# Cosine attention: the key and value projections of the next batch, back to back on TensorE

## The chip, the cores and the metric

The kernel runs on the 8 cores of one Trainium2 chip. Each core computes its own share of the output, and there is no exchange between them. The metric is the device time of the slowest core in microseconds (us). PE is TensorE, PEld its weight loads, DVE is VectorE, ACT is ScalarE, POOL is GpSimd, SP the queue that only issues transfers here.

## The reference, cut to what matters

The program is four layers of gated cross attention and feed-forward over 64 batches of 128 tokens with 128 features; the context of a batch has 77 tokens. The change lies in the attention of the second layer (L1), a cosine attention without a softmax, with an MLP behind it:

```python
Qn = _layernorm(Q, ln1_g, ln1_b)
Kn = _layernorm(K, ln1_g, ln1_b)      # K = V = ctx_1024
Vn = _layernorm(V, ln1_g, ln1_b)
q = _split_heads(Qn @ wq, B, Nq)      # 16 heads of 64: 1024 columns
k = _split_heads(Kn @ wk, B, Nk)
v = _split_heads(Vn @ wv, B, Nk)
attn = jnp.einsum('bhqd,bhkd->bhqk', _l2norm(q), _l2norm(k))
out = jnp.einsum('bhqk,bhkd->bhqd', attn, v)
x = Q + out.transpose(0, 2, 1, 3).reshape(B, Nq, INNER) @ wo + bo
h = jax.nn.gelu(_layernorm(x, ln2_g, ln2_b) @ w1 + b1, approximate=False)
return x + h @ w2 + b2
```

Since there is no softmax, the kernel multiplies keys by values first, head by head (64 x 64), sends the product through wo, and multiplies the queries by the result.

## The kernel before, in words

The stage `xattn1` is the class `CosineAttention`. Every core runs it over all 64 batches, as 16 groups of T = 4 batches (the next layer needs a maximum over all of them). Each engine has an in-order program written out by hand; there is no planner. What follows is the body for batch b of a group, which also makes the projections of batch b + 1 (`ahead`; behind the last batch that is batch 0 of the next group).

On PE, `body` (L1633 to L1661) issues, in this order:

- `project(*ahead, "k")`: six matmuls of 512 columns (L1556 to L1558) of the normalized context into PSUM slot 0;
- `attend` of batch b - 1: eight 128x128 products of transposed queries and matrix (L1604), called *attention product* below. It waits for `qts`, ACT's copy of the turned queries;
- `key_value(g, b)`: sixteen 64x64 products of values and keys (L1570) into slot 1;
- at b = 2, `mlp(g.prev(), 4)`: the last up-projection of the previous group's MLP (L1622), into bank `misc`;
- `project(*ahead, "v")`: six matmuls (the same lines) into slot 2;
- at b = 1, `mlp(g.prev(), 0)`: four transposes of the normalized sums (L1614); at b = 2, `context(g.next())`: four transposes of the next group's context (L1523) into the same bank `misc`;
- `through_wo(g, b)`: sixteen products with wo (L1585). It waits for `atb`, ACT's copy of the key-value products, and for `kc`, ACT's copy of the next keys;
- `project(*ahead, "q")`, six matmuls into slot 1; at b = 2, `queries_input(g.next())`, four transposes (L1531);
- `turn_queries(g, b)`: eight transposes (L1594) into slot 2; it waits for `vs`, DVE's scaled values of batch b + 1;
- at b = 1 the up-projections 1 to 3 of the MLP stand between these steps, and at b = 3 its down-projection (L1629) ends the body. That waits for ACT's gelu (L1743).

The bank `misc` is shared: `context` starts with

```python
wait(pe, s["QnT"], N)
wait(pe, s["hs"], (N - 1) * f.mc)
```

where N is the number of the next group, so it waits until ACT has read every up-projection of the previous group's MLP out of that bank (`hs`, L1739).

ACT's body (from L1745) goes, for each b: squares of the next keys (L1696), copy of them (`kc`, L1705), copy of the key-value products (`atb`, L1728), square roots (L1716), the MLP's and the context's copies (L1735, L1739, L1684), squares of the next queries (L1700), copy of the turned queries (`qts`, L1722), copy of the next queries (L1710), square roots, and at b = 3 the gelu of the previous group ahead of the squares of the queries. DVE's goes: at b = 1 the normalization of the previous group's sums (`norm_sums`, L1941); sums of squares (L1893), inverse norms (L1896, L1900), values times inverse norms (`vs`, L1908), copy of the matrix (`ms`, L1916); then the same for queries, and at b = 2 the split of the next inputs into two parts (L1884, L1886). POOL scales the queries (L1824).

Of the kernel before, what the change touches and what calls it, by code (L numbers as in the profile page):

```python
# [47 lines left out]
def wait(eng, sem, value):  # L48

    if value > 0:  # L50
        eng.wait_ge(sem, value)
# [1397 lines left out]
class CosineAttention:  # L1449
# [62 lines left out]
    def pe(f, pe):  # L1512
# [4 lines left out]
        def context(g):  # L1517
            N = g.n
            wait(pe, s["QnT"], N)
            wait(pe, s["hs"], (N - 1) * f.mc)  # L1520
            pe.wait_ge(s["cn"], N + 1)
            for t in range(T):
                last = pe.transpose(misc[:, t * S:(t + 1) * S], f.cn[:, t, :], k.ident[0:S, 0:S])  # L1523
            last.then_inc(s["cT"], 1)

        def queries_input(g):
            N = g.n
            pe.wait_ge(s["cnT"], N + 1)
            pe.wait_ge(s["q2"], N + 1)
            for t in range(T):  # L1530
                last = pe.transpose(misc[:, t * P:(t + 1) * P], f.Q2[:, t, :], k.ident[:])  # L1531
            last.then_inc(k.s_xT, 1)

        def project(g, b, what):
            m = g.n * T + b
            if what == "q":
                if b == 0:
                    pe.wait_ge(s["parts"], 4 * g.n + 5)
                wait(pe, s["atb"], m)
                parts, own, w, out, done = f.q_parts[g.u], slice(b * P, (b + 1) * P), 0, f.slot(1), s["q"]  # L1540
            else:
                if b == 0:
                    pe.wait_ge(s["parts"], 4 * g.n + 3)
                parts, own = f.c_parts[g.u], slice(b * S, (b + 1) * S)
                if what == "k":
                    wait(pe, s["kc"], m)
                    wait(pe, s["ms"], m - 1)
                    w, out, done = 1, f.slot(0, S), s["k"]
                else:
                    wait(pe, s["vs"], m)  # L1550
                    wait(pe, s["qts"], m - 1)
                    w, out, done = 2, f.slot(2, S), s["v"]
            (high, low), (w_high, w_low) = parts, f.w_parts
            for j in range(0, f.inner, 512):
                bank, cols = out[:, j:j + 512], slice(w * f.inner + j, w * f.inner + j + 512)
                pe.matmul(bank, high[:, own], w_high[:, cols], start=True, stop=False)  # L1556
                pe.matmul(bank, high[:, own], w_low[:, cols], start=False, stop=False)  # L1557
                last = pe.matmul(bank, low[:, own], w_high[:, cols], start=False, stop=True)  # L1558
            last.then_inc(done, 1)

        def key_value(g, b):
            m = g.n * T + b
            pe.wait_ge(s["kc"], m + 1)
            pe.wait_ge(s["vs"], m + 1)
            pe.wait_ge(s["qc"], m + 1)
            for i in range(HALF):
                for rows in range(2):
                    h = rows * HALF + i
                    c = slice(h * f.hd, (h + 1) * f.hd)
                    last = pe.matmul(f.slot(1)[rows * f.hd:(rows + 1) * f.hd, i * f.hd:(i + 1) * f.hd],  # L1570
                                     f.vs[b % 2][:, c], f.kc[b % 2][:, c], start=True, stop=True)
            last.then_inc(s["at"], 1)

        def through_wo(g, b, more):
            m = g.n * T + b
            pe.wait_ge(s["atb"], m + 1)
            if more:
                pe.wait_ge(s["kc"], m + 2)
            for i in range(HALF):
                p, half = divmod(i, f.per_pair)  # L1580
                q = slice(half * f.hd, (half + 1) * f.hd)
                for rows in range(2):
                    v = slice(rows * f.hd, (rows + 1) * f.hd)
                    out = f.slot(0)[q, rows * 512 + p * P:rows * 512 + (p + 1) * P]
                    last = pe.matmul(out, f.atb[b % 2][v, i, :], f.wo[v, i, :], start=True, stop=True)  # L1585
            last.then_inc(s["mm"], 1)

        def turn_queries(g, b, more):
            m = g.n * T + b
            if more:  # L1590
                pe.wait_ge(s["vs"], m + 2)
            pe.wait_ge(s["qn"], m + 1)
            for p in pairs:
                last = pe.transpose(f.slot(2)[:, p * P:(p + 1) * P], f.qn[b % 2][:, p * P:(p + 1) * P], k.ident[:])  # L1594
            last.then_inc(s["qt"], 1)

        def attend(g, b):
            m = g.n * T + b
            if b == 0:
                wait(pe, s["x2"], 2 * g.n - 1)  # L1600
            pe.wait_ge(s["ms"], m + 1)
            pe.wait_ge(s["qts"], m + 1)
            for p in pairs:
                last = pe.matmul(k.bank(f.O)[:, b * P:(b + 1) * P], f.qts[:, p, :], f.ms[:, p, :],  # L1604
                                 start=(p == 0), stop=(p == f.pairs - 1))
            last.then_inc(s["out"], 1)

        def mlp(g, step):
            N = g.n
            if step == 0:  # L1610
                pe.wait_ge(s["xn2"], N + 1)
                wait(pe, s["fin"], N)
                for t in range(T):
                    last = pe.transpose(misc[:, t * P:(t + 1) * P], f.xn2[:, t, :], k.ident[:])  # L1614
                last.then_inc(s["xT2"], 1)
            elif step <= f.mc:
                c = step - 1
                if c == 0:
                    pe.wait_ge(s["xT2s"], N + 1)
                else:  # L1620
                    pe.wait_ge(s["hs"], N * f.mc + c)
                pe.matmul(misc, f.w1[:, c, :], f.xT2, start=True, stop=True).then_inc(s["h"], 1)  # L1622
            else:
                pe.wait_ge(s["gelu"], N + 1)
                ahead = min(2, g.count - 1 - N)
                pe.wait_ge(s["QnT"], N + 1 + ahead)
                for c in range(f.mc):
                    for t in range(T):
                        last = pe.matmul(misc[:, t * P:(t + 1) * P], f.h[:, c, t * P:(t + 1) * P], f.w2[:, c, :],  # L1629
                                         start=(c == 0 and t == 0), stop=(c == f.mc - 1), skip_group_check=True)  # L1630
                last.then_inc(s["y"], 1)

        def body(g, has_prev, has_next):  # L1633
            for b in range(T):
                ahead = (g, b + 1) if b < T - 1 else (g.next(), 0)
                more = b < T - 1 or has_next
                if more:
                    project(*ahead, "k")
                if b > 0:
                    attend(g, b - 1)  # L1640
                elif has_prev:
                    attend(g.prev(), T - 1)
                key_value(g, b)
                if b == 2 and has_prev:
                    mlp(g.prev(), 4)
                if more:
                    project(*ahead, "v")
                if b == 1 and has_prev:
                    mlp(g.prev(), 0)
                if b == 2 and has_next:  # L1650
                    context(g.next())
                through_wo(g, b, more)
                if b == 1 and has_prev:
                    mlp(g.prev(), 1)
                if more:
                    project(*ahead, "q")
                if b == 1 and has_prev:
                    mlp(g.prev(), 2)
                if b == 2 and has_next:
                    queries_input(g.next())  # L1660
                turn_queries(g, b, more)  # L1661
                if b in (1, 3) and has_prev:
                    mlp(g.prev(), 3 if b == 1 else 5)
# [6 lines left out]
        for what in ("k", "v", "q"):  # L1670
            project(k.first(f.stage), 0, what)
        k.over_groups(f.stage, body)
        attend(k.last(f.stage), T - 1)
        for step in range(f.mc + 2):
# [1022 lines left out]
```

## Time and profile before

| | us |
|---|---|
| median of 3 runs | 2236.25 |
| the 3 runs | 2235.45 to 2238.3 |
| the profiled execution, its own time | 2237.98 |
| its span, core 4, the slowest | 2236.2 |
| the spans of the eight cores | 2214.8 to 2236.2 |
| busy in the span: PE, PEld | 1980.3, 1459.0 |
| busy in the span: DVE, ACT, POOL | 1549.4, 1056.8, 442.9 |

The profile is of one execution, on core 4. Busy time is the union of an engine's instructions. Matmuls are pipelined, so a row's duration is longer than the step from one start to the next; where the order of work is read below, it is by starts.

### The profile page before, as it was taken

To read this page: it belongs to the slowest core of one execution; us is meant where nothing else is said; L and a number is where in the kernel's file an instruction comes from. 1 tells how busy PE (TensorE), PEld (TensorE's weight loads), DVE (VectorE), ACT (ScalarE), POOL (GpSimd) and SP (SyncE) were. 2 spreads that over 40 slices of the span, in tenths; PEclk is the share of its full clock that TensorE was granted. 3 is DMA by queue.
4 is the path that set the end of the run, shared out by engine and by line. 5 is a ranking of instruction groups with operands and counts; after the bars stand their busy time and mean duration, and the time that the engine had idled before them with its cause. 6 is when DMAs were issued, how large, how long until landed. Compare 5 with 4: busy or idle time off the path is not lost.

```text
span 2236.2 us, 48345 instructions; the slowest of 8 cores (2214.8 to 2236.2 us)
## 1 busy us (share of the span) xinstructions
PE 1980.3 (89%) x19652; PEld 1459.0 (65%) x19652; DVE 1549.4 (69%) x3905; ACT 1056.8 (47%) x1598; POOL 442.9 (20%) x506
## 2 busy tenths in 40 slices
PE   5999999699999997999999999999973768678699
PEld 3666666577777775777777777777742335455498
DVE  3777776577767766877777777777738768657544
ACT  2555555333333333666666666666641534324321
POOL 2122121000000002222223222223212016213100
PEclk9999999699999998999999999999985876585599
DMA  6000000000000000000000000000000000000100
GB/s 192 9 8 11 8 8 6 23 1 1 1 1 1 1 1 9 6 6 4 4 5 4 4 4 7 4 4 1 2 1 38 0 17 1 19 12 1 38 1 10
DMA packets 15399, 26.71 MB, mean 12 GB/s; under 512 B 4677, under 2 KB 10676, under 8 KB 14668
## 3 DMA queue, kind: packets, MB, share of 16 engines
q1 hardware_dynamic: 14084, 23.27, 3.4%
q8 instruction: 157, 2.57, 0.5%
q14 instruction: 62, 0.51, 0.1%
q10 hardware_dynamic: 1096, 0.37, 0.1%
HBM read 23.10 MB, written 0.52 MB: 11 GB/s over the span
## 4 chain that ended last, share of the span: by engine, by line
PE 47%; DVE 20%; ACT 7%; issue 4%; POOL 1%; DMA 0%; DVEq 0%; SPq 0%; POOLq 0%; ACTq 0%
PE psum L1211 8%; PE psum L1188 3%; PE psum L1189 3%; PE psum L1190 3%; PE psum L1622 3%; DVE sb_arena L1893 3%; PE psum L2338 3%; PE psum L1203 2%; PE psum L789 2%; PE psum L1556 2%; DVE sb_arena L1941 2%; PE psum L1604 2%; PE psum L1558 2%; PE psum L1557 2%; PE psum L2057 2%
## 5 line engine op out<-in xcount | busy, mean ns | idle before, releaser
L1824 POOL TENSOR_TENSOR sb_arena<-sb_arena 128x1024 f32<-128x1024 f32 x64 | 122.5, 1915 | 485.9 <-DVE sb_arena L1900 485.9
L1262 ACT ACTIVATE sb_arena<-psum 128x512 f32<-128x512 f32 x160 | 95.5, 598 | 226.0 <-PE psum L1190 224.2
L229 POOL TENSOR_TENSOR sb_ln_ve<-sb_ln_mom,sb_eps 128x4 f32<-128x4 f32 x72 | 14.4, 200 | 888.3 <-DVE sb_ln_mom L223 888.3
L1893 DVE TENSOR_REDUCE sb_arena<-sb_arena 77x16 f32<-77x1024 f32 (+1 forms) x128 | 154.7, 1208 | 50.6 <-ACT sb_arena L1700 30.9
L1556 PE MATMUL psum<-sb_rounded 128*77 128x512 f32 (+1 forms) x384 | 181.8, 473 | 5.6 <-DVE sb_rounded L1886 3.9
L1211 PE MATMUL psum<-sb_f_down,sb_arena 128*128 128x128 f32 x1280 | 183.5, 287 | 0.0
L1211 PEld LDWEIGHTS psum<-sb_f_down,sb_arena 128*128 128x128 f32 x1280 | 156.6, 192 | 33.3 <-issue 31.9
L1388 DVE TENSOR_TENSOR sb_arena<-sb_arena,psum 128x512 f32<-128x512 f32 x144 | 98.8, 686 | 114.8 <-PE psum L1190 68.1
L527 ACT ACTIVATE sb_arena<-psum 77x1024 f32<-77x1024 f32 x128 | 130.8, 1022 | 92.2 <-PE psum L414 92.2
L1557 PE MATMUL psum<-sb_rounded 128*77 128x512 f32 (+1 forms) x384 | 152.0, 396 | 0.0
L1558 PE MATMUL psum<-sb_rounded 128*77 128x512 f32 (+1 forms) x384 | 151.9, 396 | 0.0
L1188 PE MATMUL psum<-sb_rounded 128*128 128x512 f32 x320 | 140.4, 439 | 0.0
L1604 PEld LDWEIGHTS psum<-sb_arena 128*128 128x128 f32 x1024 | 122.5, 191 | 16.2 <-issue 10.4
L1604 PE MATMUL psum<-sb_arena 128*128 128x128 f32 x1024 | 126.1, 276 | 2.5 <-ACT sb_arena L1722 1.2
L1190 PE MATMUL psum<-sb_rounded 128*128 128x512 f32 x320 | 127.7, 399 | 0.0
L1189 PE MATMUL psum<-sb_rounded 128*128 128x512 f32 x320 | 127.6, 399 | 0.0
L612 DVE TENSOR_REDUCE sb_arena<-psum 128x8 f32<-128x616 f32 x128 | 101.3, 792 | 32.1 <-PE psum L394 32.1
L245 PE MATMUL psum<-sb_ident,sb_arena 128*128 128x128 f32 x224 | 46.8, 346 | 80.4 <-DVE sb_arena L237 66.7
L237 DVE TENSOR_SCALAR sb_arena<-sb_x,sb_ln_mom,sb_ln_rstd 128x128 f32<-128x128 f32 x288 | 105.1, 449 | 13.5 <-POOL sb_ln_rstd L231 13.5
L394 PE MATMUL psum<-sb_arena 32*128 32x308 f32 x512 | 103.8, 480 | 5.4 <-DVE sb_arena L612 5.4
L1700 ACT ACTIVATE sb_arena<-psum 128x1024 f32<-128x1024 f32 x64 | 65.4, 1022 | 82.8 <-PE psum L1558 82.8
L1392 DVE TENSOR_TENSOR sb_arena<-sb_arena,psum 128x512 f32<-128x512 f32 x144 | 98.9, 687 | 5.0
(293 smaller groups left out, 4615.3 us busy)
## 6 DMA issues: line engine op xcount, KB each, us to landing
sb_arena<-in_ctx_T_dram SPq DMA_DIRECT2D x20, 154.0 KB, 2.4
sb_arena<-in_ctx_tok_dram SPq DMA_DIRECT2D x16, 154.0 KB
sb_x<-in_x_dram SPq DMA_DIRECT2D x2, 1216.0 KB, 19.3
sb_x_wide<-in_f_w_dram SPq DMA_DIRECT2D x1, 2048.0 KB, 8.2
sb_arena<-in_f_w_dram SPq DMA_DIRECT2D x4, 512.0 KB, 6.9
sb_x<-in_x_dram SPq DMA_DIRECT2D x1, 1152.0 KB, 14.5
sb_f_down<-in_f_down_dram SPq DMA_DIRECT2D x1, 576.0 KB
sb_arena<-in_f_gate_dram SPq DMA_DIRECT2D x1, 576.0 KB, 3.5
```

Of the source, the lines that this page charges most:

```text
L237: last = dve.tensor_scalar(xn[g.u][:, t, :], g.tile(k.x, t), k.mom[g.u][:, t, 0:1], k.rstd[g.u][:, t:t + 1], ALU.subtract, ALU.mult)
L527: act.activation(a.pT[m % 2][:, 2 * hf:2 * hf + 2, :], k.psum[0:S, a.ST[2 * hf]:a.ST[2 * hf] + 2, :], ACT.Exp).then_inc(s["exp"], 1)
L1188: pe.matmul(out, high, f.xh[g.u], start=True, stop=False)
L1189: pe.matmul(out, high, f.xl[g.u], start=False, stop=False)
L1190: return pe.matmul(out, low, f.xh[g.u], start=False, stop=True)
L1211: last = pe.matmul(k.bank(f.Y)[:, t * P:(t + 1) * P], f.h[c % f.ring][:, t * P:(t + 1) * P], w.down[:, c, :], start=(c == 0 and t == 0), s ...
L1556: pe.matmul(bank, high[:, own], w_high[:, cols], start=True, stop=False)
L1557: pe.matmul(bank, high[:, own], w_low[:, cols], start=False, stop=False)
L1558: last = pe.matmul(bank, low[:, own], w_high[:, cols], start=False, stop=True)
L1604: last = pe.matmul(k.bank(f.O)[:, b * P:(b + 1) * P], f.qts[:, p, :], f.ms[:, p, :], start=(p == 0), stop=(p == f.pairs - 1))
L1824: pool.tensor_tensor(q, q, f.inv[1].unsqueeze(2).broadcast_to([P, HEADS, f.hd]), ALU.mult).then_inc(s["qn"], 1)
L1893: dve.tensor_reduce(f.ss[j][0:n], f.sq[j][0:n].rearrange("p (h d) -> p h d", h=HEADS), AX, ALU.add).then_inc(s["ss" + e], 1)
```

## The change

The projection of the next values moves ahead of the attention product of the batch before, directly behind the projection of the next keys. Nothing is added or removed, no buffer, semaphore or transfer changes, and no other engine's program changes.

```diff
--- before.py
+++ after.py
@@ -1636,6 +1636,7 @@
                 more = b < T - 1 or has_next
                 if more:
                     project(*ahead, "k")
+                    project(*ahead, "v")
                 if b > 0:
                     attend(g, b - 1)
                 elif has_prev:
@@ -1643,8 +1644,6 @@
                 key_value(g, b)
                 if b == 2 and has_prev:
                     mlp(g.prev(), 4)
-                if more:
-                    project(*ahead, "v")
                 if b == 1 and has_prev:
                     mlp(g.prev(), 0)
                 if b == 2 and has_next:
```

What moves, on PE, in the middle groups. L1556 to L1558 with 77 rows are a projection of keys or values, L1604 the attention product, L1570 the key-value products. First batch b = 2 before, where the MLP's last up-projection (L1622) and the transposes of the next context (L1523) stand:

```order
L1604 MATMUL psum<-sb_arena 128x128 [waits x1_qts,x1_ms]
L1604 MATMUL psum<-sb_arena 128x128 x7
L1570 MATMUL psum<-sb_arena 64x64 [waits x1_qc,x1_vs,x1_kc]
L1570 MATMUL psum<-sb_arena 64x64 x15
L1622 MATMUL psum<-sb_arena,sb_x_w 128x512 [waits x1_hs]
L1556 MATMUL psum<-sb_rounded 77x512 [waits x1_qts,x1_vs]
L1557 MATMUL psum<-sb_rounded 77x512
L1558 MATMUL psum<-sb_rounded 77x512
L1556 MATMUL psum<-sb_rounded 77x512
L1557 MATMUL psum<-sb_rounded 77x512
L1558 MATMUL psum<-sb_rounded 77x512
L1523 MATMUL psum<-sb_ident,sb_arena 128x77 [waits x1_cn,x1_hs,x1_QnT]
```

and the same batch with the change:

```order
L1556 MATMUL psum<-sb_rounded 77x512 [waits x1_qts,x1_vs]
L1557 MATMUL psum<-sb_rounded 77x512
L1558 MATMUL psum<-sb_rounded 77x512
L1556 MATMUL psum<-sb_rounded 77x512
L1557 MATMUL psum<-sb_rounded 77x512
L1558 MATMUL psum<-sb_rounded 77x512
L1604 MATMUL psum<-sb_arena 128x128 [waits x1_qts,x1_ms]
L1604 MATMUL psum<-sb_arena 128x128 x7
L1570 MATMUL psum<-sb_arena 64x64 [waits x1_qc,x1_vs,x1_kc]
L1570 MATMUL psum<-sb_arena 64x64 x15
L1622 MATMUL psum<-sb_arena,sb_x_w 128x512 [waits x1_hs]
L1523 MATMUL psum<-sb_ident,sb_arena 128x77 [waits x1_cn,x1_hs,x1_QnT]
```

The six matmuls of the values have left the place between the up-projection and the transposes; the transposes, which wait for `x1_hs`, now follow it directly. The moved projection waits, as before, for `x1_qts` and `x1_vs`.

Batch b = 3 of the same group, before (the key-value products, the values, the product with wo):

```order
L1570 MATMUL psum<-sb_arena 64x64 [waits x1_qc,x1_vs,x1_kc]
L1570 MATMUL psum<-sb_arena 64x64 x15
L1556 MATMUL psum<-sb_rounded 77x512 [waits x1_qts,x1_vs,x1_parts]
L1557 MATMUL psum<-sb_rounded 77x512
L1558 MATMUL psum<-sb_rounded 77x512
L1556 MATMUL psum<-sb_rounded 77x512
L1557 MATMUL psum<-sb_rounded 77x512
L1558 MATMUL psum<-sb_rounded 77x512
L1585 MATMUL psum<-sb_x_wide,sb_arena 64x128 [waits x1_kc,x1_atb]
L1585 MATMUL psum<-sb_x_wide,sb_arena 64x128 x15
```

and with the change:

```order
L1604 MATMUL psum<-sb_arena 128x128 [waits x1_qts,x1_ms]
L1604 MATMUL psum<-sb_arena 128x128 x7
L1570 MATMUL psum<-sb_arena 64x64 [waits x1_qc,x1_vs,x1_kc]
L1570 MATMUL psum<-sb_arena 64x64 x15
L1585 MATMUL psum<-sb_x_wide,sb_arena 64x128 [waits x1_kc,x1_atb]
L1585 MATMUL psum<-sb_x_wide,sb_arena 64x128 x15
```

Here nothing stands between the key-value products and the product with wo, which waits for ACT's copy of them (`x1_atb`). At b = 0 the order is the same; at b = 1 the transposes L1614 stand between the two.

## Rows read from the trace of the kernel before

**Rows 1.** Busy time by engine in the body of the stage: PE, PEld, DVE, ACT, POOL, granted clock, DMA

```profile
897.00:1657.00 760.00, 728.52 (x7452) 556.22 (x7450) 576.92 (x1262) 486.09 (x650) 205.40 (x205) 1.00 0.02 4
```

**Rows 2.** Timeline of batch 2: start, us, engine, line, x merged, [idle before, releaser]

```profile
1050.11 1.15 PE L1570 MATMUL psum<-sb_arena 77*64 77x64 f32 x32
...
1051.19 1.12 PE L1622 MATMUL psum<-sb_arena,sb_x_w 128*128 128x512 f32 x2
...
1052.35 0.69 ACT L1739 ACTIVATE sb_arena<-psum,sb_x_b 128x512 f32<-128x512 f32 x1 [0.35 <-PE psum L1622]
1053.55 0.43 PE L1523 MATMUL psum<-sb_ident,sb_arena 77*128 77x77 f32 x4
...
1053.76 1.22 DVE L1908 TENSOR_TENSOR sb_arena<-psum,sb_arena 77x1024 f32<-77x1024 f32 x1 [1.26 <-PE psum L1558]
...
1053.91 1.10 PE L1585 MATMUL psum<-sb_x_wide,sb_arena 64*64 64x128 f32 x32
```

**Rows 3.** Timeline of PE in batch 1: an up-projection, and the next that waits for ACT's copy

```profile
1044.02 1.02 PE L1622 MATMUL psum<-sb_arena,sb_x_w 128*128 128x512 f32 x2
...
1045.88 1.12 PE L1622 MATMUL psum<-sb_arena,sb_x_w 128*128 128x512 f32 x2
```

**Rows 4.** The chain of work that ended last, batches 2 and 3: start, us, engine, line

```profile
1052.32 0.23 PE psum L1556
...
1053.72 0.27 PE psum L1523 x4
...
1056.65 0.46 ACT sb_arena L1700
...
1061.09 2.28 DVE sb_rounded L1886
...
1064.76 1.28 ACT L1743
```

**Rows 5.** Timeline of PE in the last batch of the stage, where nothing is projected

```profile
1646.01 1.15 PE L1570 MATMUL psum<-sb_arena 77*64 77x64 f32 x32
...
1647.86 1.10 PE L1585 MATMUL psum<-sb_x_wide,sb_arena 64*64 64x128 f32 x32 [0.70 <-ACT sb_arena L1728]
```

**Rows 6.** Timeline of PE in batch 3 of a middle group

```profile
1061.36 1.15 PE L1570 MATMUL psum<-sb_arena 77*64 77x64 f32 x32
...
1063.97 1.10 PE L1585 MATMUL psum<-sb_x_wide,sb_arena 64*64 64x128 f32 x32
...
1068.02 3.84 PE L1629 MATMUL psum<-sb_x_w,sb_arena 128*128 128x128 f32 x32 [0.33 <-ACT sb_arena L1743]
```

**Rows 7.** Timeline of batch 3 of the one group that differs

```profile
1453.18 0.69 DVE L1886 TENSOR_TENSOR sb_rounded<-sb_arena,sb_rounded 128x512 fp32r<-128x512 f32 x1
...
1453.31 2.32 POOL L1824 TENSOR_TENSOR sb_arena<-sb_arena 128x1024 f32<-128x1024 f32 x1 [10.47 <-DVE sb_arena L1900]
...
1456.07 1.10 PE L1585 MATMUL psum<-sb_x_wide,sb_arena 64*64 64x128 f32 x32
...
1459.49 3.74 PE L1629 MATMUL psum<-sb_x_w,sb_arena 128*128 128x128 f32 x32
```

**Rows 8.** Timeline of PE in batch 0 of a middle group, to the first matmul of batch 1

```profile
1025.98 1.15 PE L1570 MATMUL psum<-sb_arena 77*64 77x64 f32 x32
...
1028.60 1.10 PE L1585 MATMUL psum<-sb_x_wide,sb_arena 64*64 64x128 f32 x32
...
1032.57 0.43 PE L1556 MATMUL psum<-sb_rounded 128*77 128x512 f32 x1
```

**Rows 9.** The same of batch 0 of the last group

```profile
1615.57 1.10 PE L1585 MATMUL psum<-sb_x_wide,sb_arena 64*64 64x128 f32 x32
...
1618.90 0.48 PE L1556 MATMUL psum<-sb_rounded 128*77 128x512 f32 x1
```

**Rows 10.** Timeline of batch 1 of a middle group

```profile
1038.14 0.58 ACT L1728 ACTIVATE sb_arena<-psum 128x512 f32<-128x512 f32 x1
...
1039.62 0.66 PE L1614 MATMUL psum<-sb_ident,sb_arena 128*128 128x128 f32 x4 [1.07 <-DVE sb_arena L1941]
```

## The prediction

> **What bounds the kernel now.** I read the stage's busy times first, then the timeline of one group engine by engine, then the chain of waits through it. In the body of the stage PE is busy 728.52 of 760 us at a granted clock of 1.00 (2.4 GHz) [rows 1]: the 31.5 us that it sits idle are all that a better order on PE could win there, and an order that opens new idle time is paid in full unless an old wait swallows it. A middle group lasts 49.0 us (L1585 of batch 3 at 1063.97 [rows 6] and, eight groups on, at 1456.07 [rows 7]: 392.10 / 8); 14 of the 16 groups (those with a group before and one behind) look alike, except that one has a shorter batch 3 [rows 7]. The chain through such a group is on PE from batch 1 to the query projection of batch 2, passes at 1056.65 to ACT's squares, then over DVE's split of the inputs (2.28 us) and ACT's table load for the gelu [rows 4]. The reader is to see in it that batch 2 has no slack (each step begins where the one before ends), while in batches 3, 0 and 1 PE waits for others: for the gelu ahead of L1629 [rows 6], and 1.07 us for DVE's L1941 ahead of L1614 [rows 10].
>
> **The change, part by part.** Every matmul stays; 63 value projections of six matmuls each come earlier. One projection takes from 1052.32 to 1053.72, 1.40 us [rows 4].
>
> *The new place.* The projection now asks for `qts`, which the attention product behind it asked for anyway, and for `vs` of the current batch, which the turning of queries ahead of it has waited for. So the first wait changes its holder and the second is always over: 0. What is queued behind it, attention product and key-value products, comes 1.40 us later in all cases; who waits for them is ACT's L1728, and behind that on ACT the square roots of the keys.
>
> *The old place, batch 2.* The projection stood between the last up-projection and the transposes of the next context. They share one PSUM bank, and the transposes wait until ACT has copied the up-projection out. Before, that copy ended at 1052.35 + 0.69 = 1053.04, and the transposes started at 1053.55 behind the projection [rows 2]: hidden, with half a microsecond to spare. Now nothing covers it. The price of up-projection, copy and release is in batch 1, where the next user of the bank waits in just this way: 1044.02 to 1045.88, 1.86 us [rows 3]. Before, up-projection plus projection took 1053.55 - 1051.19 = 2.36 us [rows 2]. The up-projection now starts 1.40 us later and the transposes 1.86 us behind it: 1.40 + 1.86 - 2.36 = 0.90 us later than before. The product with wo follows 0.36 us behind, as before; ACT's copy that it needs lets it go 1.85 us after the key-value products began [rows 5], and the transposes start only 1.08 + 1.86 = 2.94 us after that, so this copy is no wait. This part is on the chain, so 14 x 0.90 = 12.6 us. Bounds for one: 0 if the copy were through at once, 1.40 us if all of the time that the projection filled stood empty; a gain is excluded, since nothing on the chain gets shorter. The row is of the same instruction, the same bank and the same group, so I take it as it stands, give or take 0.05.
>
> A rule bears on this. In the trace PE stood still 1.07 us ahead of L1614 although the product with wo behind it had its copy since 1038.14 + 0.58 = 1038.72 [rows 10]. The Trainium skill says the same (TensorE: Matmul & The Clock Gate, Step-by-step: what each phase is for): only weight loads are pulled ahead, matmuls stay in program order. By that rule the ready product with wo cannot fill the new wait, and the trace agrees; if it could, this part would cost 0 instead of 12.6 us.
>
> *The old place, batches 3 and 0.* The projection covered ACT's copy of the key-value products. Without it, key-value products to product with wo take 1647.86 - 1646.01 = 1.85 us, as in the last batch of the stage [rows 5], instead of projection time on top of them: from 2.61 [rows 6] and 2.62 us [rows 8] to 1.40 + 1.85 = 3.25 us, 0.64 us more each. Is it swallowed? Batch 3: the product with wo comes at 1063.97 + 0.64 = 1064.61; from there to the down-projection PE alone needs 1459.49 - 1456.07 = 3.42 us [rows 7], so PE is there at 1068.03, and the gelu lets it go at 1068.02 anyway [rows 6]: 0.01 us. Batch 0: 1028.60 + 0.63 = 1029.23, and PE alone needs 1618.90 - 1615.57 = 3.33 us to the next keys [rows 9]: 1032.56 against 1032.57 [rows 8]: 0. Both fit to the hundredth, with no reserve; if the cover is gone, each costs 0.64 us. What is late next in batch 0, ACT's copies of the queries of batch 1, is behind DVE's sums, which do not wait for PE there.
>
> *The old place, batch 1.* L1614 follows the key-value products instead of the projection. PE reaches it at the same time, and waits for DVE as before [rows 10]: 0. ACT's copy is 1.85 - 1.08 = 0.77 us behind the end of the key-value products, inside that 1.07 us.
>
> *DVE.* In batch 2 L1908 waited 1.26 us for the values [rows 2] and will not any more. But the inverse norms it also needs are now later: their square roots stand on ACT behind the copy of the key-value products, 1.40 us late. And the next on DVE, the copy of the matrix, waits for the product with wo: 0.
>
> *The first and the last group* lack the waits of a neighbour (no gelu, or no next context), so the 0.64 us are not swallowed in about three of their batches (1 and 3 of the first, 0 of the last): 3 x 0.64 = 1.9 us, an estimate [rows 5, 6]; 0 to 3.2 us.
>
> Sum: 12.6 + 1.9 = 14.5 us more. The profiled execution took 2237.98 us by its own time, 1.7 us above the median; it would become 2252.5, and the median of runs 2236.25 + 14.5 = **2250.8 us**, +0.65%.
>
> **The rivals.**
>
> *A, nothing swallows the 0.64 us.* 28 more of them (batches 0 and 3 of 14 groups): 17.9 us more, 2268.7. It decides as soon as PE's own work behind the product with wo is longer than 3.42 or 3.33 us. For: the fit has no reserve. Against: each of the two waits is seen in the rows and is for an engine that PE does not feed in between. Part of it can come.
>
> *B, no change that can be told.* The wait in batch 2 comes, and the group gives it back where PE waits for L1941 or the gelu; only the edges remain: 2236.25 + 1.9 = 2238. For: 1.07 and 0.33 us of such waits per group. Against: both end chains over ACT and DVE that start at the query projection of batch 2, so they move with it [rows 4].
>
> *C, faster: early values shorten the chain.* If in batch 2 the square roots were not late, DVE would scale the values 1.26 us earlier in 14 groups, and if all behind it followed: 2236.25 - 14 x 1.26 = 2218.6. It decides if the transposes find the bank free and if DVE's copy of the matrix does not wait for PE. The first is against what batch 1 shows [rows 3], the second against the order of the program.
>
> *D, POOL and DVE change places.* In one group DVE's L1886 took 0.69 us, beginning at 1453.18, ahead of POOL's L1824 at 1453.31, which took 2.32 [rows 7]; in the others it took 2.28 [rows 4]. If the new times made DVE the first also in batch 1, L1941 would be early and the 1.07 us wait of 15 groups would go: 2250.8 - 15 x 1.07 = 2234.8, no change to tell. Against: one DVE instruction releases both, and its distance to them does not change. The Trainium skill has the rule (SBUF — State Buffer, Who interferes with whom): of a GpSimd instruction and a VectorE one that needs the shared ports, the first to issue holds them and the other is blocked.
>
> That the change does not do what it says is excluded by the order of the instructions.
>
> **How the numbers follow.** Forecast 0.70, A 0.14, B 0.09, C 0.04, D 0.03. The forecast's own spread is 2248 (0.85 us a group, no edges) to 2254 (0.95 and 3.2 at the edges), give or take 2 for the runs. The range reaches down to 2244, halfway to B, and up to 2262, past halfway to A. A measurement of this kernel can tell about 0.2%, 4.5 us, from no change: slower is forecast and A, 0.84; same is B and D, 0.12; faster is C, 0.04.
>
> **What would show it.** Right: L1523 in 14 groups idle about 0.9 us and released by ACT's L1739; L1585 released by L1728 with some 0.7 us idle in batches 0 and 3, but L1629 right behind the gelu; L1908 no longer released by PE; a group of 49.9 us; granted clock 1.00 in the stage. Wrong: a group of 51 us (A), of 49.0 (B) or less (C), or L1941 at half its length (D).

## The result, and the profile after

| | before | changed |
|---|---|---|
| median of all 6 runs, us | 2235.85 | 2254.36 |
| median without slow runs, us | 2235.45 | 2252.17 |
| ratio of the times, 95% interval | | 1.0077 [1.0057, 1.0097] |
| span of the slowest core in its profile, us | 2236.2 (core 4) | 2256.6 (core 1) |
| the attention stage, median of 8 cores, us | 809.3 | 827.05 |
| a middle group of the stage, us | 49.0 | 50.0 |

The second row, every ratio and all medians further on leave out runs in a slower state, in which the cores of one die show a lower clock: 2425.65 us of the changed kernel, and 2263.11 us of the one before. By that row the kernel became 16.7 us slower. The stage is taken on each core from the first start of L1523 to the last start of L1629. On the eight cores it grew by 16.7 to 18.4 us, so nearly all of the loss lies there. Spans of whole cores are no measure for it: within the kernel before alone they differ by 21.4 us (2214.8 to 2236.2), at mean clocks of 0.926 and 0.914, while its stage takes 809.1 to 810.2 us on all eight. The rows of core 4, before and then changed (one line and engine: shortest, median and longest duration in ns, first and last start):

```profile
L1523 PE MATMUL psum<-sb_ident,sb_arena x64: 227/229/362, 874.0 to 1591.7; 77*128 77x77 f32 x64
L1629 PE MATMUL psum<-sb_x_w,sb_arena x512: 275/275/582, 970.0 to 1684.1; 128*128 128x128 f32 x171
```

```profile
L1523 PE MATMUL psum<-sb_ident,sb_arena x64: 230/230/361, 869.7 to 1604.3; 77*128 77x77 f32 x64
L1629 PE MATMUL psum<-sb_x_w,sb_arena x512: 274/275/582, 968.3 to 1696.5; 128*128 128x128 f32 x171
```

1684.1 - 874.0 = 810.1 us became 1696.5 - 869.7 = 826.8 us. In the changed kernel all lines behind L1638 up to L1646 lie elsewhere, and those behind have one less: L1738 is L1739 of before, L1727 is L1728, L1742 is L1743. The rows below are of its slowest core, core 1.

Busy time in the same stretch as [rows 1] (same columns):

```profile
897.00:1657.00 760.00, 703.33 (x7249) 547.30 (x7248) 570.87 (x1252) 478.99 (x640) 203.47 (x204) 1.00 0.01 4
```

PE is now idle 56.7 of 760 us instead of 31.5, at the same clock of 1.00 (2.4 GHz). Who PE waited for in it (us in total, times, longest), before:

```profile
PE psum L1614 <- DVE sb_arena L1941: 14.9, 15, 1.1
PE psum L1629 <- ACT sb_arena L1743: 5.4, 14, 1.1
PE psum L1622 <- ACT sb_arena L1735: 5.2, 15, 0.3
...
PE psum L1585 <- ACT sb_arena L1728: 0.7, 1, 0.7
```

and changed:

```profile
PE psum L1585 <- ACT sb_arena L1727: 21.9, 32, 0.7
PE psum L1614 <- DVE sb_arena L1940: 16.8, 15, 1.2
PE psum L1523 <- issue: 11.6, 14, 0.8
PE psum L1622 <- ACT sb_arena L1734: 5.2, 15, 0.4
```

Two waits are new: the product with wo (L1585) waits 32 times instead of once for ACT's copy of the key-value products, and the transposes of the next context (L1523) wait 14 times, once a group. One is gone, that of the down-projection (L1629) for the gelu. "Issue" hides the releaser there; the timeline of batch 2, which answers to [rows 2], shows it:

```profile
1057.55 1.15 PE L1570 MATMUL psum<-sb_arena 77*64 77x64 f32 x32
...
1058.63 1.12 PE L1622 MATMUL psum<-sb_arena,sb_x_w 128*128 128x512 f32 x2
1058.75 0.60 ACT L1727 ACTIVATE sb_arena<-psum 128x512 f32<-128x512 f32 x1 [2.12 <-PE psum L1570]
1059.80 0.69 ACT L1738 ACTIVATE sb_arena<-psum,sb_x_b 128x512 f32<-128x512 f32 x1 [0.35 <-PE psum L1622]
1060.03 1.22 DVE L1907 TENSOR_TENSOR sb_arena<-psum,sb_arena 77x1024 f32<-77x1024 f32 x1
...
1060.59 0.46 PE L1523 MATMUL psum<-sb_ident,sb_arena 77*128 77x77 f32 x4 [0.83 <-issue]
...
1060.97 1.10 PE L1585 MATMUL psum<-sb_x_wide,sb_arena 64*64 64x128 f32 x32
...
1062.14 1.23 DVE L1915 COPY sb_arena<-psum 128x1024 f32<-128x1024 f32 x1 [0.90 <-PE psum L1585]
```

ACT's copy of the up-projection ends at 1059.80 + 0.69 = 1060.49, and the transposes start 0.10 us behind it. From up-projection to transposes it is now 1.96 us with nothing in between, against 2.36 with the projection in between. The row that the 1.86 us were taken from, batch 1 before, has its copy 1045.14 - 1044.02 = 1.12 us behind the up-projection, here it is 1059.80 - 1058.63 = 1.17:

```profile
1045.14 0.68 ACT L1739 ACTIVATE sb_arena<-psum,sb_x_b 128x512 f32<-128x512 f32 x1
```

PE stands idle 0.83 us ahead of the transposes. DVE no longer waits for the values (L1907), but then waits 0.90 us for the product with wo (L1915): its early start is worth nothing.

Batch 3, which answers to [rows 6]:

```profile
1069.77 1.15 PE L1570 MATMUL psum<-sb_arena 77*64 77x64 f32 x32
...
1071.61 1.10 PE L1585 MATMUL psum<-sb_x_wide,sb_arena 64*64 64x128 f32 x32 [0.70 <-ACT sb_arena L1727]
...
1073.12 1.91 ACT L1742 ACTIVATE sb_arena<-sb_arena 128x2048 f32<-128x2048 f32 x1
...
1075.09 3.17 PE L1629 MATMUL psum<-sb_x_w,sb_arena 128*128 128x128 f32 x26
```

From key-value products to product with wo it is 1.84 us. The down-projection starts 1075.09 - 1071.61 = 3.48 us behind that product, 0.06 us behind the gelu's end at 1075.03: both arrive together, and the wait has moved from the gelu to ACT's copy. Batch 0 to the keys of batch 1, as in [rows 8]:

```profile
1083.42 1.15 PE L1570 MATMUL psum<-sb_arena 77*64 77x64 f32 x32
...
1085.27 1.10 PE L1585 MATMUL psum<-sb_x_wide,sb_arena 64*64 64x128 f32 x32 [0.70 <-ACT sb_arena L1727]
...
1088.63 0.43 PE L1556 MATMUL psum<-sb_rounded 128*77 128x512 f32 x1
```

1088.63 - 1085.27 = 3.36 us against 3.97 before: what the product with wo lost, PE's wait behind it gave back. Before, PE's next keys (1032.57) came behind DVE's copy of the matrix (L1916), which ended at 1031.21 + 1.21 = 1032.42.

### The profile page after: what moved, and what is told of

Same layout as the page of the kernel before. It is cut to its first block, busy times and chain, and to the rows that moved or that the text cites. A ratio compares the mean times of both kernels' runs of the same rounds, so it can differ in the third digit from the quotient of the medians.

```text
span 2256.6 us, 48345 instructions; the slowest of 8 cores (2233.6 to 2256.6 us)
## 1 busy us (share of the span) xinstructions
PE 1977.7 (88%) x19652; PEld 1467.6 (65%) x19652; DVE 1548.2 (69%) x3905; ACT 1057.9 (47%) x1598; POOL 442.8 (20%) x506
## 4 chain that ended last, share of the span: by engine, by line
PE 49%; DVE 19%; ACT 7%; issue 4%; POOL 1%; DMA 1%; DVEq 0%; SPq 0%; POOLq 0%; ACTq 0%
PE psum L1211 7%; PE psum L1188 3%; PE psum L1190 3%; PE psum L1189 3%; PE psum L1622 3%; PE psum L2337 3%; DVE sb_arena L1892 3%; PE psum L1604 2%; PE psum L1556 2%; PE psum L1203 2%; PE psum L789 2%; PE psum L1558 2%; PE psum L1557 2%; DVE sb_arena L1940 2%; PE psum L2056 2%
## 5 line engine op out<-in xcount | busy, mean ns | idle before, releaser
L1556 PE MATMUL psum<-sb_rounded 128*77 128x512 f32 (+1 forms) x384 | 174.2, 454 | 5.1 <-DVE sb_rounded L1885 3.9
L1388 DVE TENSOR_TENSOR sb_arena<-sb_arena,psum 128x512 f32<-128x512 f32 x144 | 98.8, 686 | 115.7 <-PE psum L1190 69.0
L1558 PE MATMUL psum<-sb_rounded 128*77 128x512 f32 (+1 forms) x384 | 152.4, 397 | 0.0
L1557 PE MATMUL psum<-sb_rounded 128*77 128x512 f32 (+1 forms) x384 | 152.3, 397 | 0.0
L1604 PEld LDWEIGHTS psum<-sb_arena 128*128 128x128 f32 x1024 | 124.0, 191 | 9.4 <-issue 1.5
L1604 PE MATMUL psum<-sb_arena 128*128 128x128 f32 x1024 | 124.6, 275 | 1.2 <-ACT sb_arena L1721 1.2
L1895 DVE TENSOR_SCALAR sb_arena<-sb_arena 77x16 f32<-77x16 f32 (+1 forms) x128 | 22.2, 173 | 120.4 <-ACT sb_arena L1715 120.4
```

## The experiments

Every run has the stage time as above (median of 8 cores) and the length of a middle group (from one L1523 to the next). The ratio is to the kernel before, timed on the same chip. Three of the intervals hold 1.0000 (third, fifth and eighth row); there the times do not tell the kernels apart from the one before, but the stage does: within one kernel the stages of the eight cores lie within 1.7 us. Stage and group are read from one profiled execution of each kernel.

| kernel | median us | ratio, 95% interval | stage us | group us |
|---|---|---|---|---|
| before | 2235.45 | | 809.3 | 49.0 |
| changed | 2252.17 | 1.0077 [1.0057, 1.0097] | 827.05 | 50.0 |
| moved in batches 0, 1, 3 | 2238.81 | 1.0005 [0.9982, 1.0027] | 812.65 | 49.0 |
| moved in batch 2 alone | 2250.33 | 1.0068 [1.0053, 1.0082] | 824.1 | 50.0 |
| changed, context behind wo | 2238.65 | 1.0012 [0.9992, 1.0032] | 812.7 | 49.0 |
| before, one DVE move | 2218.92 | 0.9928 [0.9912, 0.9944] | 795.15 | 47.9 |
| before, both DVE moves | 2197.30 | 0.9836 [0.9815, 0.9856] | 771.2 | 46.2 |
| changed, both DVE moves | 2233.09 | 0.9994 [0.9960, 1.0028] | 804.65 | 48.4 |
| batches 0, 1, 3 and both DVE moves | 2215.53 | 0.9911 [0.9893, 0.9928] | 789.95 | 47.4 |
| batch 2 alone and both DVE moves | 2214.49 | 0.9907 [0.9892, 0.9923] | 785.6 | 47.2 |

**1. The change without batch 2.**

```diff
                     project(*ahead, "k")
-                    project(*ahead, "v")
+                    if b != 2:
+                        project(*ahead, "v")
...
                     mlp(g.prev(), 4)
+                if more and b == 2:
+                    project(*ahead, "v")
```

> The value projection is moved in batches 0, 1 and 3 of a group, and stays at its old place in batch 2. If the cost of the change is the uncovered copy out of the shared bank in batch 2, a middle group takes 49.0 to 49.1 us as before, L1523 is no longer idle ahead, and only the edge groups cost: 2 to 4 us over the kernel before (2238 to 2240). L1585 still waits 0.7 us for ACT in batches 0 and 3. If those waits are not swallowed (rival A), a group takes 50.3 us and the time is 2255 or more.

Measured: 2238.81 us, a group of 49.0 us, the stage 3.35 us longer. L1585 still waits for ACT 31 times between 897 and 1650 us, 21.6 us in all, and that is swallowed in all middle groups but one (see below). Rival A is out for this kernel.

**2. The change in batch 2 alone.** The same edit with the two conditions exchanged.

> The value projection is moved in batch 2 alone. If batch 2 carries the cost, a middle group takes 50.0 us as with the whole change and the time is 14 to 15 us above the kernel before (2250 to 2251). If the cost needs the moves of batches 0 and 3, the group is at 49.0 to 49.3 us and the time within 5 us of before.

Measured: 2250.33 us, a group of 50.0 us, the stage 14.8 us longer. One move of four carries most of the loss; the two halves add to 3.35 + 14.8 = 18.15 us of stage, against 17.75 for the whole.

**3. The whole change with a cover for the copy.**

```diff
-                if b == 2 and has_next:
-                    context(g.next())
                 through_wo(g, b, more)
+                if b == 2 and has_next:
+                    context(g.next())
```

> The whole change, and in batch 2 the product with wo stands ahead of the transposes of the next context, so that it covers ACT's copy out of the bank. The theory of the uncovered copy: up-projection and product with wo take some 2.1 us, the copy needs 1.95, so L1523 waits for nothing, the group is back at 49.0 to 49.1 us and the time at 2238 to 2241. If the key-value work that comes 1.40 us later were the cause instead (ACT's late square roots, DVE's late values), nothing comes back: 50.0 us a group, 2254.

Measured: 2238.65 us, a group of 49.0 us, the stage 3.4 us longer. Its timeline in batch 2:

```profile
1062.64 1.15 PE L1570 MATMUL psum<-sb_arena 77*64 77x64 f32 x32
1063.72 1.12 PE L1622 MATMUL psum<-sb_arena,sb_x_w 128*128 128x512 f32 x2
1064.78 1.10 PE L1585 MATMUL psum<-sb_x_wide,sb_arena 64*64 64x128 f32 x32
1065.82 0.49 PE L1523 MATMUL psum<-sb_ident,sb_arena 77*128 77x77 f32 x4
```

The product with wo fills the time of the copy, and nothing waits: the transposes start 2.10 us behind the up-projection, with no idle time recorded. ACT's square roots are as late as in the changed kernel (they stand behind its copy of the key-value products), and that costs nothing. This settles the cause in batch 2: it is the bank's copy that lost its cover, not the 1.40 us by which key-value products and square roots come later.

**4. What does the swallowing, first half.** In the kernel before, the waits that swallow are for chains over DVE, and on those DVE meets POOL. POOL's instruction and DVE's L1886 in batch 3 of a middle group, in the kernel before:

```profile
1060.91 1.90 POOL L1824 TENSOR_TENSOR sb_arena<-sb_arena 128x1024 f32<-128x1024 f32 x1 [10.18 <-DVE sb_arena L1900]
1061.09 2.28 DVE L1886 TENSOR_TENSOR sb_rounded<-sb_arena,sb_rounded 128x512 fp32r<-128x512 f32 x1
```

DVE's L1941 in batch 1, and POOL's instruction beside it:

```profile
1036.83 2.73 DVE L1941 TENSOR_SCALAR sb_arena<-sb_arena 128x128 f32<-128x128 f32 x4
```

```profile
1037.06 1.90 POOL L1824 TENSOR_TENSOR sb_arena<-sb_arena 128x1024 f32<-128x1024 f32 x1 [0.63 <-DVE sb_arena L1900]
```

The edit, in DVE's program: `inverse_norms` runs `between()` behind its sum of squares and ahead of the wait for ACT's square root, and `parts(g.next(), "q")` of batch 2 is done there.

```diff
+            between()
             dve.wait_ge(s["n" + e], m + 1)
...
+                def between():
+                    if b == 2 and has_next:
+                        parts(g.next(), "q")
                 if more:
-                    inverse_norms(*ahead, "q")
-                if b == 2 and has_next:
-                    parts(g.next(), "q")
+                    inverse_norms(*ahead, "q", between)
```

> The kernel before, with DVE's split of the next queries (L1884, L1886) moved from behind the inverse norms of the queries to ahead of the square root's arrival, where DVE stands idle 1.37 us and POOL is idle too. If POOL holds DVE's second instruction up for 1.6 us in 14 of 15 groups, L1886 takes 0.7 us in all of them and each group shortens as the one exceptional group did, by 1.1 us: 16 us less, 2220. If DVE's split is not on the path, no change.

Measured: 2218.92 us, a group of 47.9 us. L1629 no longer waits for the gelu in any middle group; L1614 still waits up to 1.1 us for DVE.

**5. Both halves.** In addition `norm_sums(g.prev())` goes from the start of batch 1 into `between()` of batch 0.

```diff
-                if b == 1 and has_prev:
-                    norm_sums(g.prev())
...
+                    if b == 0 and has_prev:
+                        norm_sums(g.prev())
```

> The kernel before, with both DVE pieces that meet POOL's scaling of the queries moved ahead of the inverse norms: the split in batch 2 and the normalization of the sums (L1941) in batch 0. If the 1.07 us that PE waits in batch 1 are due to L1941 held up behind POOL, that wait goes too: a group of 46.8 to 47.0 us, 30 to 33 us less than before, about 2204.

Measured: 2197.30 us, a group of 46.2 us, a larger gain than expected: L1622's wait for ACT, 0.34 us a group, is gone with the 1.07 us of L1614. In the kernel before, ACT's square roots ahead of that copy had waited for a DVE instruction behind L1941. DVE's two pieces there (in this kernel L1941 is L1942), and the busy times of the stage's body:

```profile
1051.69 0.69 DVE L1886 TENSOR_TENSOR sb_rounded<-sb_arena,sb_rounded 128x512 fp32r<-128x512 f32 x1
...
1076.74 1.11 DVE L1942 TENSOR_SCALAR sb_arena<-sb_arena 128x128 f32<-128x128 f32 x4 [0.29 <-POOL sb_arena L1818]
```

```profile
897.00:1600.00 703.00, 701.67 (x7268) 546.15 (x7268) 532.23 (x1253) 476.93 (x641) 202.92 (x204) 1.00 0.02 5
```

Ahead of POOL's instruction the four L1942 take 1.11 us instead of 2.73, and L1886 0.69 instead of 2.28. PE is busy 701.67 of 703 us, and the list of its waits in that stretch is empty.

**6. The change on top of that.**

> The changed kernel with the same two DVE moves. With less waiting for DVE and the gelu, nothing is left to swallow the 0.64 us of batches 0 and 3, while the 1.0 us of batch 2 stays: a group 2.0 to 2.3 us longer than in the kernel before with the same two moves (49 us), a difference of 30 to 35 us between the two, against 17.7 between the kernels of this case; about 2236. If the 0.64 us are hidden by something else than these waits, the difference stays at 17 to 19 us, about 2222.

Measured: 2233.09 us, a group of 48.4 us; the stage is 804.65 - 771.2 = 33.45 us longer than with the value projection at its old place, against 17.75 us without the DVE moves. The same change costs almost twice as much once PE has no other waits that the profile lists.

**7 and 8. The same, taken apart.** Run 1 and run 2 with both DVE moves.

> The value projection moved in batches 0, 1 and 3 only, with both DVE moves. By the theory that the 0.64 us of batches 0 and 3 were only swallowed by waits for DVE and the gelu, which the DVE moves took away, a group takes 46.2 + 2 x 0.64 = 47.5 us, some 20 us more than the kernel before with the DVE moves (2218). If batches 0 and 3 cost nothing by themselves, 46.2 us and 2198.

> The value projection moved in batch 2 only, with both DVE moves. Batch 2 had no slack before, so its cost is the same here: a group of 46.2 + 1.0 = 47.2 us, some 14 us more than the kernel before with the DVE moves (2212).

Measured: groups of 47.41 and 47.22 us against 46.21, so 1.20 and 1.01 us, together 2.21; the kernel of run 6 has 48.42 - 46.21 = 2.21. Batch 2 costs 1.0 us with and without the DVE moves. The other three batches cost 1.20 us with them and nothing without. That is not two times 0.6: taken from key-value products to those of the next batch (means of nine middle groups on core 5, kernel of run 5 and then of run 7), batch 3 went from 12.88 to 13.51 us, batch 0 from 9.51 to 9.97, and batch 1, whose next batch keeps its values at the old place, from 12.59 to 11.33 + 1.40 = 12.73 (the 1.40 us are the projection that the stretch no longer holds). In batch 1 the transposes L1614 are too short a cover once they do not wait for DVE:

```profile
1081.27 1.15 PE L1570 MATMUL psum<-sb_arena 77*64 77x64 f32 x32
1082.35 0.66 PE L1614 MATMUL psum<-sb_ident,sb_arena 128*128 128x128 f32 x4
1083.12 1.10 PE L1585 MATMUL psum<-sb_x_wide,sb_arena 64*64 64x128 f32 x32
```

The product with wo comes 1.85 us behind the key-value products there too, the bare time of ACT's copy.

## Why the prediction was right, and where its sizes were off

- *The direction and the place.* Forecast: 14 groups lose 0.90 us each in batch 2, the copy out of the shared bank losing its cover. Run 2 has that loss by itself, run 3 takes it away with a cover and nothing else. The 12.6 us of this term were some 14.0: 1.0 us a group. The term that was mis-sized is the 1.86 us taken from batch 1 [rows 3]; up-projection to transposes took 1.96 us (1058.63 to 1060.59), outside the 0.05 allowed. Half of the difference lies ahead of ACT's copy, which began 1059.80 - 1058.63 = 1.17 us behind the up-projection, and in batch 1 of the kernel before 1.12 us. That half could be read beforehand: in batch 2 it was 1052.35 - 1051.19 = 1.16 us already [rows 2]. The other half lies behind the copy, 0.10 us to the transposes against 1045.88 - 1045.82 = 0.06 us to the next up-projection; why, the runs do not show.
- *Batches 3 and 0.* Forecast: 0.64 us each, swallowed by the waits for the gelu and for DVE, with no reserve. Product with wo to the down-projection 3.48 us and to the next keys 3.36 us, against 3.42 and 3.33 forecast. Run 1 shows middle groups of 49.0 us with these moves in place, and runs 6 and 7 that it is those waits that swallow them: with the waits gone, 0.63 us of batch 3 and 0.46 us of batch 0 are paid. Rival A was the right mechanism for another kernel.
- *Batch 1.* Forecast 0: L1614 still waits for DVE, 1.2 us at most, and run 1 loses nothing there in its middle groups. With the DVE moves it is no longer 0 (run 7: 0.14 us).
- *DVE.* Forecast: the values wait no more, and the matrix copy then waits for the product with wo. Both are in the rows. Rival C fell on the second.
- *The edges.* Forecast 1.9 us. Run 1 has 3.35 us of stage, and 1.0 of it is another matter: the one group of 47.9 us [rows 7], in which DVE came ahead of POOL, has 48.8 us in run 1, though DVE is still ahead there. Its batch 3 had no wait for the gelu to swallow anything (key-value products to those of the next batch, core 4: 12.86 us before, 13.52 in run 1), and its batch 0 swallowed only a part (9.53 and 9.95 us). I had named that group and counted it among the 14 all the same; the edges proper took some 2.4 us.
- *Rival B* is out: the wait of L1614 for DVE did not shrink (14.9 us before, 16.8 changed, 15 times each), so nothing was given back there, and what the wait for the gelu gave back went to batch 3's own 0.64 us. *Rival D* did not come by itself in any group. That rival had the right mechanism all the same: the kernels of runs 4 and 5 bring it about by hand.
- *The sum.* 14.5 us forecast; the stage grew by 17.75: 1.4 more in batch 2, 1.0 in the odd group, 0.5 at the edges. Some 0.35 us are left over and were not traced; run 2 is 0.8 us over its 14.0 too, 0.4 of it in the first group that has the wait (L1523 to L1523, 44.4 to 45.8 us). The median came to 2254.36, or 2252.17 by the second row, against 2250.8, inside the range. The forecast's own spread was summed wrongly: its upper terms give 2236.25 + 14 x 0.95 + 3.2 = 2252.75 and not 2254, and they left the odd group out. In stage time the spread ends at 16.5 us, short of the 17.75 measured.

What was not tried is a bank of its own for the transposes: the kernel's PSUM tensor has eight banks, and the three slots, the outputs and `misc` use them all in this stage.

## What to carry to other kernels

A step that seems to stand in the wrong place can be the cover of a copy: before it is moved, look at what stood behind it for a wait on an engine that reads what stood ahead of it, here a shared PSUM bank, and price the bare round trip from a place in the same trace that has it. A wait on a bound engine that costs nothing does so only as long as another wait takes it up: the same move cost 17.75 us of stage in one kernel and 33.45 in another whose other waits were gone. When both kernels leave the bound engine idle, the better question is what it waits for; here two DVE pieces moved a few instructions ahead gave 1.6% (2197.30 us), more than the change cost.

## What the runs showed of the hardware

DVE and POOL hinder each other strongly in this stage. The four 128x128 normalizations take 2.73 us when POOL's 128x1024 multiplication (1.90 us) runs beside them and 1.11 us ahead of it; the 128x512 subtraction takes 2.28 us behind the start of POOL's and 0.69 us ahead of it. The Trainium skill (SBUF — State Buffer, Who interferes with whom) says that the one that issues first holds the shared ports and the other is blocked for the length of that instruction. The trace agrees: L1886, started at 1061.09, ended at 1063.37, 0.56 us behind the end of POOL's at 1062.81, and where DVE was first, POOL's took 2.32 us instead of 1.90 [rows 7]. Each of the two blocks is 1.6 us. Without the first a group became 1.1 us shorter (run 4), without the second 1.7 us more (run 5), 2.8 in all, and PE lost all the waits that the profile had listed for it.
